# First attention: bias columns loaded a stage earlier, the late Wv blocks issued by GpSimd, k and q projected ahead of Wv's split

## What was changed

The three bias columns (bq, bk, bv) are loaded by SyncE in the front stage, into a tile of their own that lives through the kernel, with a semaphore of their own. In the attention stage the loads of the two Wv blocks move from SyncE's queue to GpSimd's, with a semaphore `late_in`. The splits of Wv move behind the k and q projections of the prologue on ScalarE and VectorE, and TensorE waits for them, and for the zeroing of v, only ahead of the first values. VectorE's zeroing of v comes behind the parts of x, and its wait for the rest of h behind the Wv splits.

```diff
@@ stage_front, sync
                 sp.dma_start(keep["raw"][:, i], rows_of(A["L0_attn_" + name])[:, k]).then_inc(keep["raw_in"], 16)
+
+            for i, name in enumerate(("bq", "bk", "bv")):
+                sp.dma_start(keep["bias"][:, i], column(A["L0_attn_" + name], 128), allow_slow_non_contiguous=True).then_inc(keep["bias_in"], 16)
...
@@ stage_attention
-    bq = sb("bq", [128, KE], F32)
-    bk = sb("bk", [128, KE], F32)
-    bv = sb("bv", [128, KE], F32)
+    bq, bk, bv = (keep["bias"][:, i] for i in range(3))
+    bias_in = keep["bias_in"]
+    late_in = sem("attn_raw_late")
...
@@ sync
-            for t, name in ((bq, "bq"), (bk, "bk"), (bv, "bv")):
-                sp.dma_start(t[:, :], column(A["L0_attn_" + name], 128), allow_slow_non_contiguous=True).then_inc(w_in, 16)
             sp.dma_start(wo[:, :, :], rows_of(A["L0_attn_Wo"])).then_inc(w_in, 16)
             sp.dma_start(bo[:, :], A["L0_attn_bo"].partition_broadcast(1)).then_inc(w_in, 16)
-            for i in range(AHEAD, len(raws)):
-                sp.wait_ge(raw_low, i - AHEAD + 1)
-                if i > AHEAD:
-                    sp.wait_ge(raw_in, 16 * i)
-                name, k = ATTENTION_WEIGHTS[i]
-                sp.dma_start(raw[:, i % AHEAD], rows_of(A["L0_attn_" + name])[:, k]).then_inc(raw_in, 16)
             sp.wait_ge(zero_done, 1)
...
@@ gpsimd
             norm.pool_inverse(pool, eps, minus_half, at_first)
+            for i in range(AHEAD, len(raws)):
+                pool.wait_ge(raw_low, i - AHEAD + 1)
+                if i > AHEAD:
+                    pool.wait_ge(late_in, 16 * (i - AHEAD))
+                name, k = ATTENTION_WEIGHTS[i]
+                pool.dma_start(raw[:, i % AHEAD], rows_of(A["L0_attn_" + name])[:, k]).then_inc(late_in, 16)
...
@@ scalar
-            for i, (w, scale, k) in enumerate(raws):
-                act.wait_ge(raw_in, 16 * max(i + 1, AHEAD))
-                act.activation(w[:, 0, k], raw[:, i % AHEAD], ACT.Copy, scale=scale).then_inc(raw_high, 1)
-            act.wait_ge(w_in, 16 * 5)
-            act.activation(bq[:, :], bq[:, :], ACT.Copy, scale=HD ** -0.5).then_inc(bq_done, 1)
-            act.wait_ge(bq_done, 1)
-            act.wait_ge(v_zeroed, 4)
+            def weights_high(some):
+                for i in some:
+                    w, scale, k = raws[i]
+                    if i < AHEAD:
+                        act.wait_ge(raw_in, 16 * AHEAD)
+                    else:
+                        act.wait_ge(late_in, 16 * (i - AHEAD + 1))
+                    act.activation(w[:, 0, k], raw[:, i % AHEAD], ACT.Copy, scale=scale).then_inc(raw_high, 1)
+
+            weights_high(range(AHEAD))
...
             x_parts(at_first)
+            act.wait_ge(bias_in, 16 * 3)
+            act.activation(bq, bq, ACT.Copy, scale=HD ** -0.5).then_inc(bq_done, 1)
+            act.wait_ge(bq_done, 1)
             for m in range(KE, KE + 2):
                 k_parts(m)(act, -1)
                 q_parts(m)(act, -1)
+            weights_high(range(AHEAD, len(raws)))
+            act.wait_ge(v_zeroed, 4)
             heads.act_exps(act, -1, NH)
...
@@ tensor
             pe.wait_ge(consts, 4)
-            pe.wait_ge(w_in, 16 * 5)
-            pe.wait_ge(raw_low, len(raws))
-            pe.wait_ge(v_zeroed, 4)
+            pe.wait_ge(w_in, 16 * 2)
+            pe.wait_ge(raw_low, AHEAD)
...
             heads.pe_scores(pe, -1, NH, ring.claim, q(-1), keys)
+            pe.wait_ge(raw_low, len(raws))
+            pe.wait_ge(v_zeroed, 4)
             project_v(KV)(pe, -1)
...
@@ vector
+            weights_low(range(AHEAD))
+            x_parts(at_first)
             dve.wait_ge(zero_done, 1)
             for parity in range(2):
                 for part in range(2):
                     dve.tensor_copy(v[:, parity, part, :, :, 1].rearrange("p j i d -> p (j i) d"),
                                     zero[0:TR, :, 0:HD].to_broadcast([TR, 4 * NJ, HD])).then_inc(v_zeroed, 1)
-            x_parts(at_first)
-            for i in range(1, 4):
-                dve.wait_ge(h_in[i], 16)
             dve.wait_ge(consts, 4)
-            dve.wait_ge(w_in, 16 * 5)
+            dve.wait_ge(bias_in, 16 * 3)
...
                 k_parts(m)(dve, -1)
                 q_parts(m)(dve, -1)
+            weights_low(range(AHEAD, len(raws)))
+            for i in range(1, 4):
+                dve.wait_ge(h_in[i], 16)
             heads.dve_first(dve)
```

More of the change, by code:

```diff
@@ L1127, in _, with weights_low @@
             prepare(lambda j: h[:, j:j + 1], at_first)
[L1128 to L1131, removed]
+            def weights_low(some):
+                for i in some:
+                    w, scale, k = raws[i]
+                    dve.wait_ge(raw_high, i + 1)
+                    dve.scalar_tensor_tensor(out=w[:, 1, k], in0=raw[:, i % AHEAD], scalar=scale, in1=w[:, 0, k].bitcast(F32),
+                                             op0=ALU.mult, op1=ALU.subtract).then_inc(raw_low, 1)
+            weights_low(range(AHEAD))
+            x_parts(at_first)
             dve.wait_ge(zero_done, 1)
@@ L3042, in build @@
         keep["h"] = big("h")
-        keep["raw_in"] = sem("attn_raw_in")
+        keep["raw_in"], keep["bias_in"] = sem("attn_raw_in"), sem("attn_bias_in")
+        keep["bias"] = whole.enter_context(nc.sbuf_tensor("attn_bias", [128, 3, 8], F32))
         keep["h_in"] = [sem(f"h_in{i}") for i in range(4)]
```

## The computation

```python
q = _split_heads(x @ Wq + bq, h)
k = _split_heads(x @ Wk + bk, h)
v = _split_heads(x @ Wv + bv, h)
scale = 1.0 / jnp.sqrt(jnp.float32(ATTN_DIM))
pattern = jnp.einsum('bhid,bhjd->bhij', k, q) * scale
prob = jax.nn.softmax(pattern, axis=-2)
out = jnp.einsum('bhis,bhid->bhsd', prob, v)
...
return concat @ Wo + bo
```

## Baseline

| | us |
|---|---|
| median of three runs | 4098.86 |
| the three runs | 4090.39, 4098.86, 4113.7 |
| the profiled execution, its own time | 4096.12 |
| its span in the profile | 4094.5 |
| TensorE matmul busy | 3559.4 (87% of the span) |
| VectorE busy | 2741.4 (67%) |
| ScalarE busy | 2287.8 (56%) |
| GpSimd busy | 1241.3 (30%) |

### One profiled run, no edit

The page is one execution under the profiler, slowest core; times in us unless marked ns, Lnnn a source line. Parts: engine busy times, 40 slices in busy tenths (PEclk is TensorE's granted clock), DMA queues, the critical chain, the costliest instruction groups (busy, mean ns, idle before and its releaser), DMA issues. The chain is left out here.

```text
span 4094.5 us, 85796 instructions
## 1 busy us (share of the span) xinstructions
PE 3559.4 (87%) x26342; PEld 3165.0 (77%) x26342; DVE 2741.4 (67%) x6596; ACT 2287.8 (56%) x5806; POOL 1241.3 (30%) x1873
## 2 busy tenths in 40 slices
PE   0299999999999978999999997899576298999989
PEld 0288889888888876777777775899454198999989
DVE  8677777777777775666666665666465644666566
ACT  0288888888888864555555554666344033444433
POOL 1144444444444330222222222222453171000044
PEclk9999999999999988999999998999788599999999
DMA  3633333333333320000000000555110021333333
GB/s 97 149 91 90 90 90 90 86 93 88 91 89 89 86 73 1 7 10 12 12 6 12 12 11 13 195 191 181 44 40 18 21 60 47 112 119 119 95 109 92
DMA packets 195192, 299.67 MB, mean 73 GB/s; under 512 B 29060, under 2 KB 130469, under 8 KB 194099
## 3 DMA queue, kind: packets, MB, share of 16 engines
q0 software_dynamic: 76800, 168.33, 15.7%
q1 hardware_dynamic: 116434, 129.99, 10.3%
q10 hardware_dynamic: 1888, 0.54, 0.1%
HBM read 123.45 MB, written 94.63 MB: 53 GB/s over the span
## 5 line engine op out<-in xcount | busy, mean ns | idle before, releaser
L633 ACT ACTIVATE lat_prob<-lring,lat_neg_max 96x96 f32<-96x96 f32 (+2 forms) x795 | 276.0, 414 | 391.5 <-DVE lat_neg_max L666 391.5
L492 POOL TENSOR_SCALAR attn_prob<-attn_prob,attn_inv_sum 96x288 f32<-96x288 f32 x259 | 259.4, 1002 | 734.6 <-DVE attn_inv_sum L511 734.5
L461 ACT ACTIVATE attn_prob<-ring,attn_neg_max 96x288 f32<-96x288 f32 x777 | 375.0, 488 | 117.9 <-DVE attn_neg_max L505 116.2
L666 DVE TENSOR_REDUCE lat_neg_max<-lring 96x1 f32<-96x96 f32 (+2 forms) x795 | 235.3, 347 | 152.1 <-PE lring L589 150.2
L505 DVE TENSOR_REDUCE attn_neg_max<-ring 96x1 f32<-96x288 f32 x777 | 305.9, 445 | 9.1 <-PE ring L419 2.5
L606 PE MATMUL lat_p_o<-lat_prob_t,lv 96*32 96x288 f32 (+2 forms) x1578 | 306.5, 331 | 0.0
L925 POOL DMA_DIRECT2D k_t<-k_of_pair x524 | 274.6, 531 | 77.4 <-DVE k_of_pair L1108 43.8
L419 PE MATMUL ring<-k_t,q_t 128*96 128x288 f32 x1554 | 273.3, 310 | 5.0 <-DVE q_t L1108 2.2
L1967 ACT ACTIVATE ex_act<-ex_p_g 128x384 f32<-128x384 f32 (+1 forms) x256 | 123.5, 482 | 274.4 <-PE ex_p_u L126 191.2
L588 PE MATMUL lring<-lk_t,lq_t 128*96 128x96 f32 (+2 forms) x1590 | 265.4, 292 | 7.3 <-DVE arr_logits L1663 4.1
L115 ACT ACTIVATE attn_prob_t<-attn_p_t 96x864 fp32r<-96x864 f32 x257 | 228.3, 888 | 72.5 <-PE attn_p_t L432 70.0
(11 more groups left out here) (472 smaller groups left out, 11458.9 us busy)
## 6 DMA issues: line engine op xcount, KB each, us to landing
k_t<-k_of_pair POOLq DMA_DIRECT2D x524, 144.0 KB, 3.0
xs<-zero_rows SPq DMA_DIRECT2D x64, 640.0 KB, 3.3
ex_raw<-in_L_ffn_ew POOLq DMA_DIRECT2D x48, 512.0 KB, 4.1
ex_x<-xs SPq DMA_DIRECT2D x32, 384.0 KB, 5.7
ys<-ex_y SPq DMA_DIRECT2D x32, 384.0 KB, 2.6
ex_x<-xs SPq DMA_DIRECT2D x32, 360.0 KB, 5.4
ys<-ex_y SPq DMA_DIRECT2D x32, 360.0 KB, 4.5
sh_x<-rows SPq DMA_DIRECT2D x32, 288.0 KB, 3.5
```

Of the source, the lines that this page charges most:

```text
L461: act.activation(self.prob[:, hd % 2, j], self.scores(hd, j), ACT.Exp, bias=self.neg_max[:, hd % 2, j:j + 1], accum_out=self.row_sum[:, hd ...
L492: pool.tensor_scalar(p, p, self.inv_sum[:, hd % 2, 2:3], None, ALU.mult).then_inc(self.scaled2.sem, 1)
L633: act.activation(self.prob[:, hd % 2, self.row[j]:self.row[j] + TR * (j + 1)], self.place(hd, j), ACT.Exp, bias=self.neg_max[:, hd % 2, j: ...
```

## On the chip

Run time stayed within half a per cent, down by 0.27%.

The kernel after takes 4094.02 us (median of 22 runs), the kernel before 4104.79 us beside it (22 runs). The ratio is 0.9973, 95% interval 0.9961 to 0.9986: about 11 us faster, 0.27%.

A forecast was written before the change was run, and what follows sets the result against it. The prediction took a chain of loads and preparations, no engine, to set the pace at the first attention's entry. A gain of 15 us less 1.7, given as about 13.5, led to 4085 us, 8 times in 10 between 4071 and 4097.

The forecast's parts named there:

- the main term: At the entry of the first attention, the first k projection starts at 152 to 153 us instead of 167.72: a gain of 15.
- The parts of x at about 150.2 us: Before the first projection, the parts of x follow the last Wk block and end at about 150.2 us, 0.82 us for them.
- The projection at 152 to 153 us: First k projection of the first attention waits for Wo, 1 MB taking 4.6 us at 228 GB/s once transfers end at 148 us.
- The early issue of Wo: At the attention's entry, SyncE issues Wo some 10 us earlier, no longer behind three bias loads that last until 150.98 us.
- Wv on GpSimd's queue: At the attention's entry, Wv blocks take 4.1 us each on GpSimd's queue and should land during the k and q chain.
- The feared case: Wv blocks ahead of the key copies take ten times 4.1 us; first scores some 25 us later, 4124 us; chance of slower 0.04.
- The 1.7 us that Wv's late splits give back: Behind the k and q chain, Wv's splits on ScalarE and VectorE delay the first values and softmax by about 1.7 us.
- To the end: Behind the first attention's entry, the barriers carry the gain of about 13.5 us to the end of the kernel.

## Review

### Why the kernel gained what it did, and where the forecast was off

**Main cause.** The kernel is 0.27% faster (ratio 0.9973, interval 0.9961 to 0.9986, about 11 us), because the first projections of k and q, and the parts of x that they need, no longer stand behind the second Wv block, its splits and the zeroing of v. Counted from the first load of the attention stage, the first projection starts at 27.01 us in the kernel before, at 16.86 us with this reordering alone (all loads issued by SyncE in the old places), at 24.46 us with the moved loads alone in the old order, and at 16.28 us with both. The stage was 8.47, 2.22 and 10.37 us shorter. The ratios of these two (0.9981, interval 0.9962 to 1.0, and 0.9995, interval 0.9976 to 1.0015) agree with that, but alone would not tell the halves apart; the starts on the timeline do, each read from one execution.

**The total.** The forecast was 13.5 us off 4098.86, or 4085 us, between 4071 and 4097; 4094.02 us was measured, beside 4104.79 us for the kernel before in the same runs. It put three chances in four on a change of less than 0.5%, and that is what came. Of the 9 us between 4085 and 4094.02, 6 are the kernel before, whose 22 runs have a median of 4104.79 us where three runs had 4098.86; the gain itself was 10.8 us. (The sum as written, 15 less 1.7, is 13.3 and not 13.5.) That the gain came within 3 us of the forecast is in part luck: the main term was 4.3 us too large, and 1.1 us came back later in the stage that no step had named.

**The parts of x at about 150.2 us, right behind the splits of Wk.** Right: they end at 150.16 us in the kernel after, and with TensorE's wait for Wo taken away the projection starts at 150.15 us.

**The projection at 152 to 153 us: the step that failed.** The forecast had the projection start there, as soon as Wo had landed. It started at 157.06 us, so the term of 15 us, for a projection that starts earlier, was 10.7. The sum let Wo begin at 148 us, where a window of the trace happened to end, and gave it 4.6 us at 228 GB/s. But the loads of h go on behind 148 us (the last one landed at 151.19 us in the kernel before, and at 153.00 us once Wo ran among them), and Wv's first block joins them. The DMA engines were full until 154 us in the kernel after. With Wv held back until Wo had landed they were full until 152 us, and the projection started at 155.10 us: 2.0 us of the error was Wv beside Wo, and the remaining 2 to 3 us were h and Wo themselves and the thin end of the transfer, 188 GB/s from 152 to 154 us.

**The early issue of Wo.** The forecast began with SyncE's three bias loads ahead of Wo. In the new order they cost hardly anything: with the reordering alone Wo was issued at 151.14 us and the projection started at 157.25 us, and with the whole change Wo was issued at 140.78 us and the projection started at 157.06 us. (In the old order the moved loads alone gained 2.55 us, by a second Wv block that came earlier.) Until about 149 us the loads of h held the DMA engines anyway. Behind them the late Wo found the engines nearly idle (a share of 0.25 from 150 to 152 us) and made up for that: it moved, with Wv behind it, at up to 361 GB/s, while the early Wo moved among the loads of h, at 227 to 245 GB/s from 148 to 152 us. The Trainium skill, "DMA: Bandwidth & Descriptors", section "Issuing engines are not separate DMA queues", says that issuing from several engines saves only the sequencer's time, since all transfers share the same 16 DMA engines. The trace agrees: the Wv block issued by GpSimd at 146.33 us took 8.8 us, and with it held back the projection that waits for Wo started at 155.10 us instead of 157.06.

**Wv on GpSimd's queue.** The forecast gave each block 4.1 us; they took 8.8 and 3.7. Their lateness did not hold up the keys, since the first copies were issued at 160.71 us, after GpSimd had waited for VectorE for 4.48 us, and Wv's split began only at 165.37 us. The feared case, key copies held up behind Wv, came up only when the projection started earlier still: with the wait for Wo moved to the loop the scores waited 4.86 us for the copies, and the stage gained 3.3 of 6.65 us. The forecast's case for a slower kernel, blocks that take ten times as long, gave the scores a delay of 25 us without a working: the copies wait for the first block alone, so 41 us from 146.33 us put them at about 188 us, and the scores 5.6 us behind them as in the kernel after are some 16 us later than 177.15 (an estimate from these rows).

**The 1.7 us that Wv's late splits give back.** Right in size where it was looked for: the first scores came 10.67 us earlier and the first values 9.15, so the splits took 1.5 us there, and the first step of the softmax 8.84, which is 1.8. But it did not reach the end as the sum had it: the next stage began 10.30 us earlier, so 1.15 us came back between the first values and the end. That stretch took 1332.84 us in the execution of the kernel before, 1331.69 us in the one after, and 1331.83 us with the loads alone, whose splits stand in the old places; so it is not the late splits that came back. What it is, with one execution of each, stays open.

**To the end.** The next stage begins 10.30 us earlier, and the ratio of 22 runs carries that to the end of the kernel (10.3 of 4104.79 would be 0.9975). One profiled execution did not show it: its granted clock was 0.66 in the mean from 1920 to 1960 us, where the execution before held 1.00, and the spans came out equal (4094.6 and 4094.5 us). An execution of the reordering alone, whose clock was 1.00 in that stretch, had a span of 4082.3 us.

### What to carry to other kernels

Where engines wait at the start of a stage, list the waits of the first heavy instruction one by one, and move each to the instruction that first needs what it waits for; here one more such wait, for a weight used much later, was worth another 3.3 us of the stage. The issue of a load is worth moving only if the DMA engines have room when it is issued: look at the DMA share of the stretch, and at what is queued, to its end and not to the edge of a window. For a change of 0.3%, measure the length of the stage in the trace, beside the total: a granted clock of 0.66 over 40 us of another stage hid it in one execution. Even a stage length carries what the change did not do (here 1.4 us by when TensorE's clock rose, and about 1 us in the loop), so read the start of the instruction that was to move as well.

### What was not expected of the hardware

- With h and Wo as the only loads, the DMA engines moved 224 to 228 GB/s at a share of 1.1 (148 to 152 us); in the kernel after, from 152 to 154 us, they moved 369 GB/s at 1.03. A full share is no fixed rate.
- The same twelve matmuls of the second k and q pair followed each other at 0.13 us in the kernel after and at 0.24 us with the reordering alone, though the windows of both read a granted clock of 1.00. The trace's list of granted clocks begins with a rise at 160.96 us in the one and at 166.14 us in the other, and a window ahead of its first entry reads 1.00 whatever the pace is. In both kernels TensorE had run the first twelve matmuls at 0.24 us after some 11 us of idleness; in the first the rise came 3.9 us behind the first of them and in the second 8.9 us. With the loads alone it came 8.4 us behind, in the kernel before 3.9.
